# Position attention of a one-core macaron stack: unrolled over pairs of tiles, products on GpSimd, its norm and statistics inside the stage

### Which function is being tuned?

```python
x = x + 0.5 * _L1_ffn_ref(_layernorm(x), ...)
x = x + _L1_attn_ref(_layernorm(x, axis=-1), L1_attn_Wq, L1_attn_Wk, L1_attn_Wv, L1_attn_Wo)
x = x + 0.5 * _L1_ffn_ref(_layernorm(x), ...)

def _L1_attn_ref(query, Wq, Wk, Wv, Wo):
    L, N, E = query.shape            # L = 2, N = 1024, E = 128; 16 heads of 8
    q = relu(query @ Wq.T); k = relu(query @ Wk.T); v = query @ Wv.T
    # split into N*16 heads of width 8
    q_ = concat([q * sin, q * cos]); k_ = concat([k * sin, k * cos])   # angles go by L
    kv = einsum('nld,nlm->ndm', k_, v)
    z = 1.0 / maximum(einsum('nld,nd->nl', q_, k_.sum(axis=1)), 1e-6)
    return (einsum('nld,ndm->nlm', q_, kv) * z) @ Wo.T
```

### Which lines change?

The stage is one block. The loop is gone: the eight pairs are written out for each engine.

- The norm lies inside: VectorE normalises all 16 tiles, pair by pair (L2085), TensorE turns a pair two steps ahead (L1969), ScalarE copies it (L2020), and the projection reads it there. The copy on GpSimd is gone.
- ScalarE takes q and k of both tiles with one instruction (128x512, L2027) and v with another (L2028); `po_qk` and `po_v` have three places in place of two.
- GpSimd does the products q_i * k_j (`multiply`, L1940) and, behind `attend`, the products weight * v_j for all four (i, j) (`weigh`, L1949).
- VectorE's `attend` keeps the sums over a head, the angle and the denominator, and divides the weights by it (128x64, L2069) rather than the result (128x256).
- The two parts are added by TensorE: for each i two matmuls against the identity accumulate in PSUM, which turns and adds at once (L1988), in place of one transpose for each i.
- `add` is one instruction of 128x256 (L2076), three pairs behind `attend`, and the statistics of its two tiles follow at once (`measure(k, pair(c))`). The flag `k.measured` is set, so that the expert stage behind begins at L1380.

The order on TensorE, in the middle of the stage: before, one pair is three groups.

The diff, cut to its core:

```diff
+        qkv_ps = lambda c: k.banks[:, B * (c % 2):B * (c % 2 + 1), :]
+        pair = lambda c: range(c, NT, CT)
...
+            def multiply(c):
+                pool.wait_ge(qkv_out.sem, qkv_out.at(c + 1))
+                if c >= 2:
+                    pool.wait_ge(weights.sem, weights.at(c - 1))
+                q, key = qk[:, c % QK, :, 0:P], qk[:, c % QK, :, P:2 * P]
+                nc.gpsimd.tensor_tensor(prod[:, c % 2], q.unsqueeze(2).to_broadcast([P, B, B, P]),
+                                        key.unsqueeze(1).to_broadcast([P, B, B, P]), ALU.mult).then_inc(prod_ready.sem, 1)
+            def weigh(c):
+                pool.wait_ge(weights.sem, weights.at(c + 1))
+                if c >= 2:
+                    pool.wait_ge(attn_t.sem, attn_t.at(c - 1))
+                nc.gpsimd.tensor_tensor(weighted_v[:, c % 2].rearrange("p a j (h d) -> p a (j h) d", d=D),
+                                        sim[:, c % 2].rearrange("p a j h -> p a (j h)").unsqueeze(3)
+                                        .to_broadcast([P, B, B * H, D]),
+                                        v[:, c % QK].rearrange("p j (h d) -> p (j h) d", d=D).unsqueeze(1)
+                                        .to_broadcast([P, B, B * H, D]), ALU.mult).then_inc(weighted.sem, 1)
+            for c in range(CT + 1):
+                if c < CT:
+                    multiply(c)
+                if c >= 1:
+                    weigh(c - 1)
...
+            def turn_attention(c):
+                pe.wait_ge(weighted.sem, weighted.at(c + 1))
+                if c >= 1:
+                    pe.wait_ge(attn_t_out.sem, attn_t_out.at(c))
                 for b in range(B):
-                    ins = nc.tensor.transpose(turn_ps[:, b * P:(b + 1) * P], at_tok[:, odd, b, :], k.ident[:])
+                    for j in range(B):
+                        ins = nc.tensor.matmul(attn_ps[:, b * P:(b + 1) * P], weighted_v[:, c % 2, b, j, :],
+                                               k.ident[:], start=(j == 0), stop=(j == B - 1))
                 ins.then_inc(attn_t.sem, 1)
...
+            for c in range(CT + 2):
+                if c < CT:
+                    project(c)
+                if c >= 2:
+                    turn_attention(c - 2)
+                if c + 2 < CT:
+                    turn_x(c + 2)
+                if c >= 2:
+                    project_out(c - 2)
...
+                dve.wait_ge(prod_ready.sem, prod_ready.at(c + 1))
+                if c >= 2:
+                    dve.wait_ge(weighted.sem, weighted.at(c - 1))
+                nc.vector.tensor_reduce(sc.rearrange("p a b h -> p (a b h)"),
+                                        prod[:, c % 2].rearrange("p a b (h d) -> p (a b h) d", d=D), axis=AX.X, op=ALU.add)
...
+                nc.vector.tensor_tensor(sc, sc, den[:].unsqueeze(2).to_broadcast([P, B, B, H]),
+                                        ALU.mult).then_inc(weights.sem, 1)
...
+                xs = k.x[:, c::CT, :]
+                nc.vector.tensor_tensor(xs, xs, out_ps(c).rearrange("p (b d) -> p b d", d=P),
+                                        ALU.add).then_inc(added.sem, 1)
+                nc.vector.drain()
+                measure(k, pair(c))
...
+            for c in range(CT + 3):
+                if c < CT:
+                    attend(c)
+                if c >= 3:
+                    add(c - 3)
+    k.measured = True
```

More of the change, by code:

```diff
@@ L1939, in _, with turn_x @@
+            for c in range(CT + 1):
[3 more added lines that the diff above has]
+                    weigh(c - 1)
         @block.tensor
         def _(pe):
-            def project(c, odd):
-                pe.wait_ge(tile_in.sem, tile_in.at(c + 1))
-                if not isinstance(c, int) or c >= 2:
+            def turn_x(c):
+                pe.wait_ge(n_.xn_ready.sem, n_.xn_ready.at(B * (c + 1)))
+                if c >= 2:
+                    pe.wait_ge(x_t_out.sem, x_t_out.at(c))
+                for b, t in enumerate(pair(c)):
+                    ins = nc.tensor.transpose(x_ps(c)[:, b * P:(b + 1) * P], k.xn[:, t, :], k.ident[:])
+                ins.then_inc(x_t.sem, 1)
@@ L1959, in project_out @@
                 for b in range(B):
-                    ins = nc.tensor.matmul(out_ps[:, b * P:(b + 1) * P], at_T[:, b, :], wo[:], start=True, stop=True)
+                    ins = nc.tensor.matmul(out_ps(c)[:, b * P:(b + 1) * P], at_T[:, c % 2, b, :], wo[:],
+                                           start=True, stop=True)
                 ins.then_inc(out.sem, 1)
+            turn_x(0)
+            turn_x(1)
             pe.wait_ge(loaded.sem, loaded.at(48))
-            project(0, 0)
-            with pe.Fori(0, CT // 2 - 1) as j:
-                for odd in range(2):
-                    project(2 * j + odd + 1, 1 - odd)
-                    project_out(2 * j + odd, odd)
@@ L1978, in read @@
+            def read(c):
                 act.wait_ge(qkv.sem, qkv.at(c + 1))
-                if not isinstance(c, int) or c >= 2:
-                    act.wait_ge(attn.sem, attn.at(c - 1))
-                for b in range(B):
-                    nc.scalar.activation(qk[:, odd, b, :], qkv_ps[odd][b][:, 0:2 * P], ACT.Relu)
-                    ins = nc.scalar.copy(v[:, odd, b, :], qkv_ps[odd][b][:, 2 * P:3 * P])
-                ins.then_inc(qkv_out.sem, 1)
+                if c >= QK:
+                    act.wait_ge(weighted.sem, weighted.at(c - QK + 1))
+                nc.scalar.activation(qk[:, c % QK], qkv_ps(c)[:, :, 0:2 * P], ACT.Relu)
+                nc.scalar.copy(v[:, c % QK], qkv_ps(c)[:, :, 2 * P:3 * P]).then_inc(qkv_out.sem, 1)
@@ L1986, in read_turned @@
             def read_turned(c):
                 act.wait_ge(attn_t.sem, attn_t.at(c + 1))
-                nc.scalar.copy(at_T[:].rearrange("p b d -> p (b d)"), turn_ps[:, 0:B * P]).then_inc(attn_t_out.sem, 1)
-            read(0, 0)
-            with act.Fori(0, CT // 2 - 1) as j:
-                for odd in range(2):
-                    read(2 * j + odd + 1, 1 - odd)
-                    read_turned(2 * j + odd)
-            read(CT - 1, 1)
-            read_turned(CT - 2)
-            read_turned(CT - 1)
+                if c >= 2:
+                    act.wait_ge(out.sem, out.at(c - 1))
@@ L2000, in _, with attend @@
+                nc.scalar.copy(at_T[:, c % 2].rearrange("p b d -> p (b d)"), attn_ps).then_inc(attn_t_out.sem, 1)
+            n_.roots_of(act)
+            read_x(0)
+            read_x(1)
+            for c in range(CT + 2):
+                if c < CT:
+                    read(c)
+                if c >= 2:
+                    read_turned(c - 2)
+                if c + 2 < CT:
+                    read_x(c + 2)
         @block.vector
         def _(dve):
[L2002 to L2006 removed]
+            def attend(c):
+                dve.wait_ge(prod_ready.sem, prod_ready.at(c + 1))
+                if c >= 2:
+                    dve.wait_ge(weighted.sem, weighted.at(c - 1))
+                sc = sim[:, c % 2]
+                flat = sc.rearrange("p a b h -> p (a b) h")
+                nc.vector.tensor_reduce(sc.rearrange("p a b h -> p (a b h)"),
+                                        prod[:, c % 2].rearrange("p a b (h d) -> p (a b h) d", d=D), axis=AX.X, op=ALU.add)
@@ L2013, in attend @@
[L2013 to L2020 removed]
+                nc.vector.tensor_tensor(den[:], sc[:, :, 0, :], sc[:, :, 1, :], ALU.add)
@@ L2021, in attend @@
                 nc.vector.drain()
                 nc.vector.tensor_scalar_max(den[:], den[:], PO_EPS)
-                nc.vector.tensor_tensor(at, at, part[:], ALU.add)
                 nc.vector.drain()
```

98 lines of the change are left out of this document (38 added, 60 removed).

### Where does the old version spend its time?

How to read it: one execution, slowest core, us unless ns; L and a number is a source line. 1 busy time by engine, 2 the same in 40 slices (tenths; PEclk the granted TensorE clock), 3 DMA queues, 4 the chain that set the end, 5 groups by cost and what they waited for, 6 DMA issues and landing times. The chain is left out here.

```text
span 2239.6 us, 35939 instructions
## 1 busy us (share of the span) xinstructions
PE 1850.4 (83%) x11864; PEld 1449.0 (65%) x11895; DVE 1683.9 (75%) x4329; ACT 1171.2 (52%) x2207; POOL 1024.6 (46%) x904
## 2 busy tenths in 40 slices
PE   4888877968888799957997997997994679999856
PEld 3666664746666677735775885765883467777734
DVE  7899975879899787766777775676677856777787
ACT  3777753237777565524555553334553245666332
POOL 4898951238998655502654762002662421111022
PEclk9999998979999989977998998998996879999978
DMA  3000000000000033305432431002440010000000
GB/s 123 1 1 1 1 12 1 3 1 1 1 1 1 1 105 119 100 5 124 130 117 52 133 125 59 1 0 67 135 128 6 0 49 1 2 1 2 1 0 20
DMA packets 57189, 91.49 MB, mean 41 GB/s; under 512 B 8664, under 2 KB 19736, under 8 KB 56880
## 3 DMA queue, kind: packets, MB, share of 16 engines
q1 hardware_dynamic: 57008, 89.25, 13.6%
HBM read 87.34 MB, written 1.88 MB: 40 GB/s over the span
## 5 line engine op out<-in xcount | busy, mean ns | idle before, releaser
L1041 POOL TENSOR_TENSOR unit_hid_low<-unit_hid,unit_hid_high 128x512 fp32r<-128x512 f32 x272 | 352.9, 1298 | 280.6 <-ACT unit_hid_high L1217 280.3
L800 DVE SCALAR_TENSOR_TENSOR pk_chosen<-bank,pk_least,pk_sums 128x1024 f32<-128x1024 f32 x256 | 325.6, 1274 | 44.4 <-issue 37.2
L665 ACT COPY pk_sums<-bank 128x1024 f32<-128x1024 f32 x256 | 261.2, 1021 | 123.3 <-PE bank L563 122.9
L563 PE MATMUL bank<-pk_pick,pk_sim_both 128*128 128x512 f32 x512 | 190.1, 453 | 106.6 <-DVE pk_chosen L800 106.6
L479 POOL TENSOR_TENSOR pk_chosen<-pk_chosen 128x1024 f32<-128x1024 f32 (+1 forms) x126 | 265.5, 2110 | 13.6 <-DVE pk_chosen L800 13.6
L1098 PE MATMUL bank<-unit_x_high,units_high 128*128 128x512 f32 x544 | 222.4, 409 | 19.4 <-ACT unit_gact L1210 8.3
L1099 PE MATMUL bank<-unit_x_low,units_high 128*128 128x512 f32 x544 | 218.0, 401 | 0.0
L1100 PE MATMUL bank<-unit_x_high,units_low 128*128 128x512 f32 x544 | 217.8, 400 | 0.0
L1217 ACT CAST unit_hid_high<-unit_hid 128x512 fp32r<-128x512 f32 x272 | 166.7, 613 | 55.6 <-DVE unit_hid L1364 27.8
L563 PEld LDWEIGHTS bank<-pk_pick,pk_sim_both 128*128 128x128 f32 x512 | 78.6, 192 | 165.1 <-DVE pk_chosen L800 128.5
L1210 ACT ACTIVATE unit_gact<-bank,units_small 128x512 f32<-128x512 f32 x136 | 93.7, 689 | 104.8 <-PE bank L1100 102.7
(11 more groups left out here) (404 smaller groups left out, 4456.3 us busy)
## 6 DMA issues: line engine op xcount, KB each, us to landing
unit_comb<-comb_dram SPq DMA_DIRECT2D x136, 256.0 KB, 3.2
unit_comb<-comb_dram SPq DMA_DIRECT2D x272, 128.0 KB, 3.1
raw<-in_geglu_units SPq DMA_DIRECT2D x3, 774.0 KB, 6.9
raw<-in_swiglu_units SPq DMA_DIRECT2D x3, 768.0 KB, 9.7
dh_w<-in_de_w SPq DMA_DIRECT2D x1, 1024.0 KB, 6.0
out_x<-x_res SPq DMA_DIRECT2D x1, 1024.0 KB, 5.1
raw<-in_geglu_units SPq DMA_DIRECT2D x1, 967.5 KB, 10.3
raw<-in_swiglu_units SPq DMA_DIRECT2D x1, 960.0 KB, 12.4
```

Source lines behind the costliest of these rows:

```text
L563: ins = nc.tensor.matmul(sums_ps[:, 2 * b + e, :], both[:, i % 2, h, :], pk.pick[:, e * PK_K // 2:(e + 1) * PK_K // 2, :].rearrange("p i j ...
L665: nc.scalar.copy(sums_sb[:, b, :].rearrange("p (e n) -> p e n", e=2), sums_ps[:, 2 * b:2 * b + 2, :]).then_inc(sums_out.sem, 1)
L800: nc.vector.scalar_tensor_tensor(chosen[:, h, :].rearrange("p (e n) -> p e n", e=2), sums_ps[:, 2 * b:2 * b + 2, :], least2[:, i % 2, h:h ...
L1041: nc.gpsimd.tensor_tensor(hid_low[:, i % HB, :], hid[:, i % HB, :], hid_high[:, i % HB, :].bitcast(FP32), ALU.subtract).then_inc(hidden.se ...
```

### How long did it take before?

| | us |
|---|---|
| median of 3 runs | 2242.89 (2240.65 to 2244.3) |
| span of the profiled execution, first to last instruction | 2239.6 |
| from the norm's first instruction (956.47) to the expert stage's L1380 (1016.58) | 60.1 |
| of it, first product 968.43 to first bn_stats 1012.07 | 43.6 |
| VectorE, whole program | 1683.9 busy, 75% |
| TensorE, whole program | 1850.4 busy, 83% |
| GpSimd, whole program | 1024.6 busy, 46% |

### Did it help?

Run time went down by 0.68%.

| | median us | ratio to before, 95% interval |
|---|---|---|
| before | 2241.77 (2240.58 to 2244.3, 4 runs) | 1 |
| changed | 2226.29 (2225.06 to 2229.42, 4 runs) | 0.9932 [0.9918, 0.9947] |
| changed, run again with other kernels | 2226.69 (2217.89 to 2229.14, 6 runs) | 0.9925 [0.9907, 0.9944] |

The ratio is 15.2 us off 2241.77, forecast 14.5. In whole time 2228.4 was forecast and 2226.29 measured; 1.1 of these 2.1 us come from the kernel before, whose median is 2241.77 with one run more, where the forecast started from 2242.89. Single runs of one text spread over up to 13 us (the kernel before, 2231.84 to 2244.57 in one group), and the 957 us ahead of the stage, which no kernel here changes, ended between 952.1 and 960.8 in the traces.

A forecast was written before the change was run, and what follows sets the result against it. No engine is full: a chain over the engines, eight pairs at about 5.2 us, bounds the stage. First sums 965.5, seven rounds of 4.0, the tail and next head save 14.5 us: 2242.9 - 14.5 = 2228.4, range 2224.5 to 2237.

The forecast's parts named there:

- The start: Stage entry: normalising from 958.40, projection at half clock, copies, GpSimd's product of 1.27; first sums at 965.5, before the first product at 968.43.
- The next stage's head: Expert stage begins at L1380 without 4.5 us of statistics, but GpSimd's clear makes L1380 0.94 instead of 0.17.
- VectorE's round is 3.8 to 3.9 throughout: VectorE per pair: 3.65 with wake-ups plus waits for GpSimd; first pairs, without additions, about 3.8 too.
- 4.0 for the jitter: Round length taken for all seven rounds, from TensorE 3.85 and VectorE 3.9, which depend on each other through `multiply`.
- The lock wait of 0.25: VectorE's angle, due 2.1 us after the weights, waits about 0.25 for GpSimd's `weigh` and `multiply`, ending at some 2.4.
- TensorE at full clock: TensorE's sum per pair: 3.85 us at full clock, 6.4 at half, making it as tight as VectorE.
- The lock between VectorE and GpSimd: VectorE instructions with two SBUF operands, or a tensor_scalar on SBUF, wait for a GpSimd instruction in flight; reductions do not.
- The tail: After the last weights at 995.8: weighing, matmuls, copy, output, addition, statistics and hops, 5.2 us; stage ends at 1001.0.
- A: Rival: TensorE's clock stays at half or falls back; whole, 2241.4 us, chance 0.08; a third of rounds, 2234.5.
- B: Rival: GpSimd's patterns or the shared port cost more, round 4.95, 2235 us; with A in part, chance 0.27.
- C: Rival: GpSimd becomes the bound and locks VectorE out wholly; round 5.9 or 6.9, kernel 2248.9 us, chance 0.03.
- D: Rival: no jitter and the locks missed, rounds 3.65, 2.5 us more gained, 2226 us; chance 0.10 with better.

The follow-up runs named there:

- experiment 8: Changed kernel with GpSimd's clear of its buffer moved behind L1380: 2224.41 us, 0.9942 of the kernel before; stage and head 44.60 us.
- Experiment 5: Changed kernel with six unread matmuls added in TensorE's pause ahead of the first turn: 2225.76 us, 0.9938 of the kernel before; stage and head 42.64 us.
- experiment 7: Changed kernel with TensorE projecting three pairs ahead instead of two, with a fourth q/k buffer: 2222.74 us, 0.9924 of the kernel before; stage and head 44.58 us.
- experiment 4: Changed kernel with the q*k products back on VectorE, GpSimd keeping those with v: 2226.74 us, 0.9952 of the kernel before; stage and head 46.26 us.
- experiment 9: Changed kernel rerun, and with later clear plus: filled pause; first three products on VectorE; those and projecting three ahead. Ratios to before 0.9925, 0.9924, 0.9921, 0.9917.

### Why was the prediction right, and where it was not?

**The start.** First sums forecast at 965.5; they came 9.09 after L202, at 965.56 in the time of before. It was right to the step: the first product took 1.27 (GpSimd 965.30).

**The next stage's head.** L1380 at 0.94, as priced; experiment 8 shows the clear as its cause, since moving it alone gives back 0.76 at L1380 and little else.

**The rounds: the sum right, its shape wrong.** Forecast 7 x 4.0 = 28.0, measured 26.82. The step "VectorE's round is 3.8 to 3.9 throughout", with "4.0 for the jitter", failed in both directions: none of the seven rounds lies in the 3.8 to 4.3 that was named as the sign of being right, and two are near the 5 that was named as a sign of being wrong.
- *Late rounds*, 3.61 instead of 3.9. VectorE's own work was sized right (3.55 forecast). The lock wait of 0.25 was not there: I had `weigh` start when the weights are done and `multiply` behind it. In fact `multiply` comes first and doesn't need the weights: it starts 0.2 before they end (988.29; they end at 988.51), `weigh` ends at 990.67, and the angle, due at 990.64, takes its usual 0.23. Both GpSimd instructions lie under addition, statistics and sums, which took no longer in any run here.
- *Early rounds*, 2.66 and 3.40. With no addition and no statistics VectorE has 2.15 a pair, as the 2.2 of the forecast; I forecast 3.8 with two lock waits in each, 1.6 together; 0.5 came in the first round and 1.3 in the second.
- *Third and fourth*, 5.13 and 4.77, were in no step. I took TensorE as busy "nearly without a pause"; it paused 3.27 before the first turn, the clock fell, and the fourth projection stood behind that turn in its queue, so GpSimd had its fourth product 2.6 us late. Experiment 5 shows that the clock made them long (2.4 of the 2.8 us gained there lie in these two), 7 that without the fourth projection in that place VectorE doesn't pause (the 1.21 that full clock had left). In the fourth round the excess is the held-up division, 1.07.

**TensorE at full clock** was over-sized: 3.85 a pair forecast. Four turning matmuls take 0.89 from start to start, not 1.20; two output projections, which I took them from, take 0.52 here and not 0.60, and the four cost less than twice that. Its pair is 1.30 + 0.89 + 0.22 + 0.52, some 2.9, and the wait for ScalarE in it 0.24. It had slack after all, and slack is what costs it the clock.

**GpSimd** was sized right, 1.27 and 1.06 forecast, 1.26 to 1.34 and 1.06 to 1.08 measured.

**The lock between VectorE and GpSimd** was right as a mechanism. In the eleven traces in which GpSimd does the weighing, instructions on two SBUF operands, and a tensor_scalar (968.55 in experiment 7), took longer than alone beside a GpSimd instruction and ended within 0.1 us of it; only the product of 974.23 in experiment 4 ran on for 0.55. Sums, additions and statistics took the same beside GpSimd as alone. The Trainium skill, SBUF — State Buffer, section "SBUF: two separate sides", says that the lock is held for the whole instruction, by whoever started first; the traces agree both ways, since GpSimd's weighing too took 1.46 instead of 1.07 where it met a VectorE product (971.97 in experiment 9).

**The tail.** From the last sums to the reciprocal I had 9.1 (993.5 to 1001.4, then 0.94 and 0.28), measured 9.51; turn and output projection of the seventh pair were at half clock (1.76 and 1.23). In experiment 5 they took 1.16 and 0.68, and the tail 9.24.

**The rivals.** A, the clock, was partly true: 2.8 us by experiment 5 where I priced a third of the rounds at 6. B and C: dear patterns and a full lock-out did not occur; D's 3.65 was the late round, at 3.61. That the forecast came within 2.1 us has some luck in it: against 4.0 a round, the first two are 1.9 shorter, the last three 1.1 shorter, the third and fourth 1.9 longer.

**Where the gain is from.** Unrolling 2.9, of which 1.4 is the clock of the first projections; statistics inside 2.7, which it is only once VectorE has room; products on GpSimd 0.84 net of the clock that they cost. The remaining 8.7 (15.1 less these) is the norm inside, the division of the weights, the parts added on TensorE, the single addition and the tile copies dropped. None of these was tried by itself, so more than half of the gain is shown for them together and not for any one. By the table 2.0 us separate the written-out kernel from the changed one ahead of the first sums (11.08 to 9.09) and 8.0 in the rounds. The prices were taken in different surroundings, so they add up only roughly.

### What carries over to other kernels?

Before you count a pause of TensorE as free, look at the clock of what comes behind it: here fewer matmuls made the stage 2.3 us longer, and useless ones in a pause made it 2.8 shorter. When you share a round between VectorE and GpSimd, write down at which moment GpSimd's instruction starts, and put it beside work that doesn't wait for it (sums, statistics, a read of PSUM); the order within the round is worth as much as the durations. Price the first rounds of a pipeline by themselves: a step that stands behind the first consumer in an engine's queue inherits its whole fill time.

### What did the runs show of the hardware that I had not expected?

- Granted clock over 32 us from about the same point of the stage: 1.00 with 2.75 us of dummy matmuls in one pause, 0.89 without, 0.80 with two transposes for four matmuls. The same projection took 1.46 at 2.4 GHz or 2.67 to 2.71 at 1.2 GHz.
- A GpSimd clear of 128x1024, which reads nothing, stretches a VectorE tensor_scalar of 128x16 from 0.18 to 0.94 (it ends at 1002.72, the clear at 1002.69).
- VectorE gets in between two GpSimd instructions that follow each other without a gap: at 970.08 the angle took 0.56 and ended as the first of the two did, and only the denominator behind it (970.72, 1.11) waited for the second.
- One text, six executions: 2217.89 to 2229.14, while its stage in two traces was 45.42 and 45.39. Over the fourteen traces, what lies ahead of L202 took 952.1 to 960.8 and what lies behind the reciprocal 1220.0 to 1225.8, so most of the spread is made outside the stage; by what stays open.
